# A two-layer decoder: audio keys and values are made in the delta stage and kept in DRAM, and the cross step is reordered

### Which function is being tuned?

```python
# delta layer, per chunk of tokens (H=16 heads of D=8)
Ui    = inv(I + tril(Bi @ KiT, -1)) @ (Vi - Bi @ W_t)
W_new = W_t + KiT @ Ui
O_i   = Qi @ W_avg * a + Qi @ W_t * c + T_mat * (Qi @ KiT) @ Ui
# second cross attention (H=16 heads of D=64, INNER=1024)
out = softmax(q @ k_text.T + rel_k) @ v_text + rel_v terms
    + (1 + tanh(alpha)) * softmax(q @ k_image.T) @ v_image
    + (1 + tanh(beta))  * softmax(q @ k_audio.T) @ v_audio
# k_audio = context[audio] @ Wk_ap, v_audio = context[audio] @ Wv_ap, one set per sequence
```

### Which lines change?

A new block, `solve_and_average`, takes the place of the four blocks of the delta stage ahead of `project_out`. VectorE's and GpSimd's arithmetic in it is the same, with the temporaries in one arena; beside it TensorE transposes the audio context of every sequence, makes the keys (8 pairs x 3 fills of 512 columns) and the values (2 halves x 12 fills of 512 columns), ScalarE empties the eight PSUM banks into staging tiles, and SyncE stores these to two DRAM tensors of 100.7 MB each. The cross stage loads keys and values of each pair from there. Its step has another order on TensorE, ScalarE and VectorE. The transposed maxima go through a fill bank. GpSimd adds the weights in pieces of up to four key tiles to four partial sums in two buffers, and TensorE adds the four in the matmul for the denominators.

```diff
@@ new block in the delta stage @@
+    fills = [("ct", 0, i) for i in range(3)]
+    for b in range(B):
+        fills += [("k", b, p, i) for p in range(HP) for i in range(3)]
+        if b + 1 < B:
+            fills += [("ct", b + 1, i) for i in range(3)]
+        fills += [("v", b, h, t) for h in range(2) for t in range(AT)]
...
+    kst = [c.sb(f"kst{i}", [P, 512]) for i in range(KEY_SLOTS)]          # KEY_SLOTS = 3
+    vst = [c.sb(f"vst{i}", [P, 4, 4, P]) for i in range(2)]
+    bank = [c.ps(f"bank{i}", [P, 512]) for i in range(KV_BANKS)]         # KV_BANKS = 8
...
+            if f[0] == "k":
+                sp.wait_ge(kv_sb, n + 1)
+                sp.dma_start(T["keys"][b, p, :, 512 * i:512 * i + 512], kst[slot][:, :]).then_inc(keys_out[slot], 16)
...
+                sp.dma_start(T["values"][b, 4 * h:4 * h + 4, :, (t - 3) * P:(t + 1) * P].rearrange("a p n -> p a n"),
+                             vst[slot][:, :, :, :].rearrange("p a t n -> p a (t n)")).then_inc(values_out[slot], 16)
...
+                mm = nc.tensor.matmul(out[:, :], wk[:, p * P:(p + 1) * P],
+                                      ctxT[b % 2][:, 4 * i:4 * i + 4, :].rearrange("p t n -> p (t n)"), start=True, stop=True)
...
+                mm = nc.tensor.matmul(out[:, :], ctxT[b % 2][:, t, :], wv[:, 512 * h:512 * h + 512], start=True, stop=True)
...
+            nc.scalar.activation(dst, src, ACT.Copy).then_inc(kv_sb, 1)
+            if f == ("v", ROOT_BATCH, 1, AT - 1):                        # ROOT_BATCH = 13
+                root()
@@ TensorE, one step of the cross stage @@
                 if lead:
-                    scores(nb, np_, 0)
-                    scores(nb, np_, 1)
-                    make(b, values[0])
+                    for g in range(3):
+                        scores(nb, np_, g)
                 if is_real(nq - 2):
-                    denominators(nq - 2)
+                    denominators(nq - 2, np_)
+                if main:
+                    make(b, *EARLY.get(p, []))
                 if lead:
-                    scores(nb, np_, 2)
-                    make(b, values[1])
-                    scores(nb, np_, 3)
-                    make(b, values[2])
-                    scores(nb, np_, 4)
-                    make(b, *keys[0])
-                    scores(nb, np_, 5)
-                    make(b, *keys[1])
+                    for g in range(3, SGROUPS):
+                        scores(nb, np_, g)
                 if main:
                     attend(b, p, 0)
-                make(b, *small)
+                    make(b, *LATE.get(p, []))
                 if lead:
-                    turn_max(nq)
-                    make(b, *keys[2])
-                    spread_max(nq)
+                    make(b, ("mx", np_))
+                    spread_max(b, np_, nq)
                 if main:
                     attend(b, p, 1)
@@ TensorE, denominators @@
-                pe.wait_ge(totals, q + 1)
-                for o in range(2):
-                    rows = slice(CD * o, CD * o + CD)
-                    mm = nc.tensor.matmul(ps_u[rows, 1, :], ones[:, 0:CD], total[:, o, :], start=True, stop=True,
+                pe.wait_ge(parted, PARTS * (q + 1))
+                for i in range(4):
+                    for o in range(2):
+                        rows = slice(CD * o, CD * o + CD)
+                        mm = nc.tensor.matmul(ps_u[rows, 1, :], ones[:, 0:CD], part[p % 2][:, o, i, :],
+                                              start=(i == 0), stop=(i == 3), skip_group_check=True)
@@ ScalarE, one step @@
                 ahead(0)
+                ahead(1)
                 weigh(0, 0)
-                ahead(1)
+                ahead(2)
                 weigh(0, 1)
-                if lead:
-                    keep(b, values[0])
                 if is_real(q - 1):
                     invert_denominators(q - 1)
-                ahead(2, values[1])
+                if main:
+                    keep(b, *EARLY.get(p, []))
                 ahead(3)
                 weigh(1, 0)
...
                 ahead(4)
+                ahead(5)
                 weigh(1, 1)
...
@@ GpSimd @@
-                            adds = [(sums, tiles[:, 0:2, :], tiles[:, 2:4, :])]
-                            adds += [(sums, sums, tiles[:, kt:kt + 2, :]) for kt in (4, 6)]
+                            adds = [(sums, tiles[:, 0:4, :], tiles[:, 4:8, :])]
                         else:
-                            adds = [(sums, sums, tiles[:, 8:10, :]), (sums[:, 0, :], sums[:, 0, :], tiles[:, 10, :]),
-                                    (sums[0:LAST, 1, :], sums[0:LAST, 1, :], tiles[0:LAST, 11, :])]
+                            adds = [(sums[:, 0:3, :], sums[:, 0:3, :], tiles[:, 8:11, :]),
+                                    (sums[0:LAST, 3, :], sums[0:LAST, 3, :], tiles[0:LAST, 11, :])]
...
-                nc.gpsimd.tensor_tensor(total[:, :, :], part[:, :, 0, :], part[:, :, 1, :], ALU.add).then_inc(totals, 1)
@@ VectorE, one step @@
                 ahead(3)
-                lower(1, 1)
                 ahead(4)
                 ahead(5)
+                lower(1, 1)
                 if main:
                     between(b, p)
                 if lead:
-                    query_maxima(nb * HP + np_)
+                    keep(b, ("mx", np_))
```

More of the change, by code:

```diff
@@ L1473 @@
 LC = 8
 BLOCKS = S // LC
-def solve_blocks(nc, c, stack, k, v, kb):
-    NB = NG * BLOCKS
[L1481 to L1504, removed]
@@ L1507, in recurrence @@
[L1507 to L1551, removed]
@@ L1554, in average, with context_fills, solve_and_average, carve @@
-def average(nc, T, const, c, stack, k, q, u, o):
-    ident, ident16, causal16, ones, eps = const
+KV_BANKS = 8
+KEY_SLOTS = 3
+ROOT_BATCH = 13
+def context_fills():
+    fills = [("ct", 0, i) for i in range(3)]
[4 more added lines that the diff above has]
+        fills += [("v", b, h, t) for h in range(2) for t in range(AT)]
+    return fills
+def solve_and_average(nc, T, const, c, k, q, v, kb, eta):
+    ident, ident16, causal16, ones, eps = const
+    NB = NG * BLOCKS
+    u, o = v, kb
+    arena = c.sb("arena", [P, 22016])
+    def carve(at, *shape):
+        n = 1
+        for e in shape:
+            n *= e
+        names = "abcde"[:len(shape)]
+        return arena[:, at:at + n].rearrange(f"p ({' '.join(names)}) -> p {' '.join(names)}",
+                                             **{x: e for x, e in zip(names, shape)})
+    sq = carve(0, 2, DW, GT)
+    ev = carve(8192, DW, GT)
+    norm = carve(12288, 2, GT)
+    ee = carve(13312, GT)
+    dots = carve(0, NB, LC, LC)
+    t = carve(4096, NB, LC, DW)
+    ts = carve(8192, DW, NB, LC)
+    total = carve(12288, 2, DW, NB)
+    w = carve(0, NG, DW, DW)
+    p = carve(128, NG, LC, DW)
+    dw = carve(256, NG, DW, DW)
+    t1 = carve(512, NG, LC, DW, DW)
+    t2 = carve(1536, NG, DW, DW, LC)
+    a = [carve(4096 * i, DW, GT) for i in range(3)]
+    fade = carve(13824, 2, DW * NG, S)
@@ L1576, in average, with key_slot @@
     act_own = c.sem("act_own")
-    block = c.block()
+    weights_in = c.sem("weights_in")
+    weights_ready = c.sem("weights_ready")
+    ctx_in = [c.sem(f"ctx_in{i}") for i in range(3)]
+    kv_ps = c.sem("kv_ps")
+    kv_sb = c.sem("kv_sb")
+    keys_out = [c.sem(f"keys_out{i}") for i in range(KEY_SLOTS)]
+    values_out = [c.sem(f"values_out{i}") for i in range(2)]
+    fills = context_fills()
+    at_fill = {f: n for n, f in enumerate(fills)}
+    block = c.block()
+    def key_slot(b, p, i):
+        n = (b * HP + p) * 3 + i
+        return n % KEY_SLOTS, n // KEY_SLOTS
@@ L1579, in _, with value_slot, load_context @@
+    def value_slot(b, h, t):
+        n = (b * 2 + h) * (AT // 4) + t // 4
+        return n % 2, n // 2
     @block.sync
     def _(sp):
+        def load_context(b, i):
+            if b:
+                sp.wait_ge(kv_ps, at_fill["ct", b - 1, i] + 1)
+            lo = TI + 512 * i
+            full = 4 if i < 2 else 3
+            sp.dma_start(cs[:, 4 * i:4 * i + full, :], T["ctx"][b, lo:lo + full * P].rearrange("(t p) d -> p t d", p=P))\
+                .then_inc(ctx_in[i], 16)
+            if i == 2:
+                sp.dma_start(cs[0:LAST, AT - 1, :], T["ctx"][b, CTX - LAST:CTX]).then_inc(ctx_in[i], 16)
+                sp.dma_start(cs[LAST:P, AT - 1, :], T["ctx"][b, CTX - (P - LAST):CTX]).then_inc(ctx_in[i], 16)
+        for dst, src in ((wk[:, :], T["cross_ka"]), (wv[:, :], T["cross_va"]), (gains[:, :], T["gains"])):
+            sp.dma_start(dst, src).then_inc(weights_in, 16)
+        for i in range(3):
+            load_context(0, i)
@@ L1581, in _ @@
         sp.dma_start(coef[:, :, :], T["coef"]).then_inc(coef_in, 16)
         sp.dma_start(rms[:, :], T["rms"]).then_inc(coef_in, 16)
+        for n, f in enumerate(fills):
+            if f[0] == "ct" and f[1] + 1 < B:
+                load_context(f[1] + 1, f[2])
+            if f[0] == "k":
+                _, b, p, i = f
+                slot, _ = key_slot(b, p, i)
```

(120 more changed lines are left out.)

354 lines of the change are left out of this document (155 added, 199 removed).

### Where does the old version spend its time?

How to read it: one execution, slowest core, us unless ns; L and a number is a source line. 1 busy time by engine, 2 the same in 40 slices (tenths; PEclk the granted TensorE clock), 3 DMA queues, 4 the chain that set the end, 5 groups by cost and what they waited for, 6 DMA issues and landing times. The chain is left out here.

```text
span 7198.3 us, 99810 instructions
## 1 busy us (share of the span) xinstructions
PE 5256.0 (73%) x32914; PEld 3589.3 (50%) x32914; DVE 4268.1 (59%) x5019; ACT 3254.6 (45%) x5357; POOL 2697.5 (37%) x1959
## 2 busy tenths in 40 slices
PE   6777799958100037888888888888888888885898
PEld 3444688847100034555555555555555555554576
DVE  7888544434898955556555655565556555654212
ACT  4555444411000005555555555555555555552334
POOL 4444100000002824555555555555555555553000
PEclk8888899979555568999999999999999999996899
DMA  0000000020000011000000000000000000000000
GB/s 16 7 8 8 19 9 11 8 76 30 0 0 2 0 43 40 25 11 23 17 25 11 22 18 25 11 20 20 25 11 20 20 25 11 20 15 18 12 9 15
DMA packets 255912, 127.00 MB, mean 18 GB/s; under 512 B 143610, under 2 KB 248530, under 8 KB 253266
## 3 DMA queue, kind: packets, MB, share of 16 engines
q1 hardware_dynamic: 255569, 122.27, 6.2%
HBM read 71.52 MB, written 50.72 MB: 17 GB/s over the span
## 5 line engine op out<-in xcount | busy, mean ns | idle before, releaser
L2477 POOL TENSOR_TENSOR cross_part<-cross_part,cross_sT 128x512 f32<-128x512 f32 (+2 forms) x1280 | 1345.9, 1056 | 150.2 <-ACT cross_sT L2375 69.9
L2196 PE MATMUL cross_ps_s<-cross_qT,cross_kT 64*128 64x256 f32 x6144 | 888.2, 417 | 328.0 <-ACT cross_sT L2367 213.5
L2367 ACT ACTIVATE cross_sT<-cross_ps_s 128x1024 f32<-128x1024 f32 x768 | 781.7, 1018 | 589.4 <-PE cross_ps_s L2196 589.4
L2563 DVE TENSOR_TENSOR cross_sT<-cross_sT,cross_ps_m 128x2048 f32<-128x2048 f32 (+1 forms) x512 | 884.3, 1748 | 135.2 <-PE cross_ps_m L2216 135.2
L2546 DVE TENSOR_TENSOR cross_run<-cross_run,cross_ps_s 128x1024 f32<-128x1024 f32 x512 | 623.7, 1218 | 539.8 <-ACT cross_sT L2367 537.4
L2196 PEld LDWEIGHTS cross_ps_s<-cross_qT,cross_kT 64*128 64x128 f32 x6144 | 571.1, 195 | 643.9 <-DVE cross_run L2546 372.1
L2477 POOL TENSOR_TENSOR cross_part<-cross_sT 128x512 f32<-128x512 f32 x256 | 325.7, 1272 | 1474.9 <-ACT cross_sT L2375 1457.3
L2375 ACT ACTIVATE cross_sT<-cross_sT 128x2048 f32<-128x2048 f32 (+1 forms) x512 | 758.8, 1482 | 163.5 <-DVE cross_sT L2563 146.6
L2232 PE MATMUL cross_ps_u<-cross_sT,cross_v 128*64 128x256 f32 (+1 forms) x6144 | 765.9, 401 | 5.4 <-DVE cross_oT L2568 5.4
L1696 PE MATMUL dout_ps<-dout_w,delta_o 128*128 x512 | 63.3, 288 | 792.4 <-DMA dout_w<-in_delta_out_dram 782.8
L2232 PEld LDWEIGHTS cross_ps_u<-cross_sT,cross_v 128*64 128x64 f32 (+1 forms) x6144 | 439.5, 144 | 338.1 <-issue 164.9
(11 more groups left out here) (362 smaller groups left out, 9943.8 us busy)
## 6 DMA issues: line engine op xcount, KB each, us to landing
skew_rel_dram<-cross_skew SPq DMA_DIRECT2D x16, 1632.0 KB, 5.5
cross_cs<-in_ctx_dram SPq DMA_DIRECT2D x16, 704.0 KB
cross_skew<-skew_rel_dram SPq DMA_DIRECT2D x16, 616.0 KB, 4.7
skew_prob_dram<-cross_pcat SPq DMA_DIRECT2D x16, 616.0 KB, 5.5
ffn_w<-in_ffn_w_dram SPq DMA_DIRECT2D x32, 256.0 KB, 2.9
experts_w<-in_moe_w_dram SPq DMA_DIRECT2D x16, 256.0 KB, 3.0
dproj_wpad<-in_delta_w_dram SPq DMA_DIRECT2D x1, 3000.0 KB, 10.2
cross_pcat<-skew_prob_dram SPq DMA_DIRECT2D x16, 152.0 KB, 3.9
```

The lines of the kernel that those rows point to most:

```text
L2196: mm = nc.tensor.matmul(ps_s[g % 2][:, o, i, :], kT[p % 2][rows, kt * P:(kt + 1) * P], qT[rows, p, :], start=True, stop=True)
L2367: nc.scalar.activation(sT[p % 2][:, :, SG_T * g:SG_T * g + SG_T, :], ps_s[g % 2][:, :, :, :], ACT.Copy)\
L2477: nc.gpsimd.tensor_tensor(dst, left, right, ALU.add).then_inc(parted, 1)
L2563: nc.vector.tensor_tensor(tiles, tiles, bc(ps_m[:, o, :], 1, hi - lo), ALU.add).then_inc(shifted, 1)
```

### How fast was the old version?

| what | value |
|---|---|
| profiled execution, its own time | 7200.04 us |
| its span | 7198.3 us |
| mean granted TensorE clock | 0.878 |
| TensorE busy (matmul), whole span | 5256.0 us, 73% |
| VectorE busy | 4268.1 us, 59% |
| ScalarE busy | 3254.6 us, 45% |
| GpSimd busy | 2697.5 us, 37% |
| moved by DMA | 127.00 MB, mean 18 GB/s |
| busy in 456 us of the cross stage (3456 to 3912 us): TensorE, VectorE, ScalarE, GpSimd | 384.35, 267.59, 266.35, 253.38 us |
| granted clock and GB/s in that stretch | 0.94, 20 GB/s |
| busy in 100 us of the delta stage (1900 to 2000 us): TensorE, VectorE, ScalarE, GpSimd | 0.00, 97.22, 0.00, 0.00 us |

### What happened to the run time?

Faster: a run takes 2.5% less time than it did.

The kernel after the change takes 7021.28 us (median of 4 runs, 7014.22 to 7025.77), the kernel before 7202.7 us (median of 4). The ratio is 0.9749, with a 95% interval of 0.9732 to 0.9766: faster by 2.5%, or 181 us. The forecast was 6650 us, a gain three times as large, and the time lies outside its range (6480 to 6860 us).

What follows compares the result with a forecast made beforehand. No engine was taken as full in the cross stage; a step's chain through TensorE, ScalarE and VectorE set its time. From 7205 us, minus 600 (cross steps), plus 60 (delta stage), gave 6665; some prologue goes too: 6650 us, between 6480 and 6860.

Steps and rivals of the forecast that it cites:

- the delta stage's cost: Delta stage, where TensorE sat idle for 783 us: with the fills it becomes about 840 us, 60 us longer.
- 6.9 us of TensorE time a step: Cross stage: projections leaving TensorE's queue, 55.7 us for values and 55.5 us for keys in 456 us.
- added 1.9 us: Cross stage, TensorE: three more pairs of matmuls for the denominators, 10.4 us becoming about 42 in 456 us.
- with the old durations: Cross step: new order walked through as a chain of about 21 us plus small fills, giving 23.8 us a step.
- The 2 to 4 us for the small fills: Cross step: allowance added to the chain of about 21 us to reach 23.8 us a step.
- the 23.8 forecast: Cross step after the change: 23.8 us, 4.7 us less than before, or 600 us over 128 steps.
- The step's length at the start: Cross step before the change: 28.5 us, from 384 value-matmul records, 24 a step, so 16 steps in 456 us.
- GpSimd's sums end nothing: Cross stage: GpSimd's sums become shorter, but nothing ends with them; no saving given.
- 1.2 us for a fill of keys: Delta stage: 256 KB transfer landing in about 3 us over three slots, plus 0.6 us copy; 450 us for 384 fills.
- the 0.87 us forecast for TensorE's part: Delta stage: one fill's time on TensorE, from 0.217 us per 256-column pass; all fills take 710 us.
- The way to slower: Delta stage: stores reach only 87 GB/s, taking 2300 us instead of 783; kernel near 8120 us. Chance of slower 0.06.

### Why was the prediction wrong: the direction and the size of the delta stage's cost held, the cross step did not?

**What made the kernel faster.** The kernel gained 2.5%, from 7202.7 to 7021.28 us, and three parts make this up. The cross stage begins 76 us later. In it the new order of ScalarE's and VectorE's queues brings the gain: with the old order put back the kernel took 7286.83 us, 265 us more. What is left of the change there, the projections made elsewhere, TensorE's new order and GpSimd's wide sums, gains nothing as it stands: with the old order a step (one pair of heads) took 29.8 us, before the change 29.6. What the new order gains with the projections still in the step was not run.

**Why the removed work gained so little, which is the main cause of the miss.** The forecast took 6.9 us of TensorE time a step away, added 1.9 us, and walked through the new order "with the old durations". This step failed: the durations were not the old ones. The projections had stood in TensorE's pauses. Without them TensorE waits idle for VectorE's running maximum (52.0 us in 456 us, 9.7 before) and for the reduced maxima (41.3 us, 15.3 before), and behind part of the pauses the granted clock is 1.2 GHz: it was 0.50 for eight score matmuls behind a pause of 3.52 us, and 0.66 for the 32 matmuls behind them, which took 5.47 us instead of 3.67. The Trainium skill, page "TensorE: Matmul & The Clock Gate", Part 1, describes a gate that halves the array's clock when TensorE has been idle; these traces agree, with 1.14 us before and 2.08 us after for the same eight score matmuls. In the mean of 456 us the granted clock was 0.89 where it had been 0.93 to 0.96. These matmuls are on the chain: the scores of the next pair, which every maximum waits for, stand behind them. With the pauses filled by matmuls whose products nothing reads, the clock rose to 0.98 and the kernel took 6771.98 us, 249 us less. The same filling took 160 us off the kernel with the old order (7286.83 to 7126.77 us).

Not all of the 249 us is the clock's. Where the loop over the sequences goes back to its start, TensorE begins the next scores late, and the trace shows nothing that it waits for ("issue"). The rows have the us in total, the times, and the longest: before the change; after it; after it with loads of a twelfth; after it with the pauses filled.

```profile
PE cross_ps_s L2196 <- issue: 30.4, 13, 2.6
PE cross_ps_s L2298 <- issue: 80.9, 13, 6.5
PE cross_ps_s L2301 <- issue: 65.0, 13, 6.0
PE cross_ps_s L2301 <- issue: 29.4, 13, 2.6
```

The change brought 50 us of this wait, and the filled pauses took 51 us of it away. It is on the chain: with loads of a twelfth the wait became 1.2 us shorter each time, and the one step of eight that holds it 1.3 us (32.3 to 31.0, from the first running maximum of this step to that of the next), while the other seven changed by at most 0.4 us. So 190 to 200 of the 249 us go with the clock, which at 0.98 was also higher than before the change. Why the wait at the loop's edge grew stays open; the forecast had no term for it.

**The 2 to 4 us for the small fills.** The forecast lumped what stands behind the last maximum. In one step of eight the new order put ScalarE's text exponential (2.68 us) behind the pair's last exponential and two fills. VectorE's sums waited 5.42 us for it, and the reduction of the maxima stood behind them in VectorE's queue. With that exponential moved ahead, on top of the filled pauses, the kernel took 6677.22 us, another 95 us less. The two together, 344 us, bring the kernel within 27 us of the forecast of 6650 us. In part this is luck. A step then took 25.0 us, not the 23.8 forecast, and 4.6 us less than before the change, where 4.7 were forecast; and it took useless matmuls and a clock (0.99) higher than that of before. So the saving walked through was about right in size only for a TensorE at nearly full clock, with the loop's edge as before and without that inversion.

**The step's length at the start.** The forecast put a step of before at 28.5 us, from the count of records in one stretch; from first to last score it was 29.6. Its sum goes by the saving alone, so little of the miss comes from this.

**GpSimd's sums end nothing.** No run separates them. In the trace GpSimd's busy time fell by 611 us and it waited for ScalarE's exponentials for longer than before (168.6 us in 456 us, then 250.2 us), so nothing shows that it ended anything in either kernel.

**The delta stage: right in size, wrong in its reason.** The forecast said 60 us longer, because the fills would last 840 us and the stores of the keys would slow them, to 1.2 us for a fill of keys. The cross stage began 76 us later. ScalarE's timeline of the kernel after around the end of the stage:

```profile
2462.69 2.07 ACT L1643 ACTIVATE dkv_vst<-dkv_bank 128x512 f32<-128x512 f32 x4 [1.85 <-DMA values_dram<-dkv_vst]
2465.46 2.06 ACT L1643 ACTIVATE dkv_vst<-dkv_bank 128x512 f32<-128x512 f32 x4 [0.70 <-DMA values_dram<-dkv_vst]
2577.31 3.62 ACT L1624 ACTIVATE dkv_arena<-delta_kb 128x4096 f32<-128x4096 f32 x1 [109.78 <-POOL delta_kb L1576]
```

The fills of fourteen sequences (717 of 816) were done 605 us after the first projection, 0.84 us each, close to the 0.87 us forecast for TensorE's part. A key tile landed in 2.0 us in the median, not 3, so the stores of the keys did not slow the fills. Then ScalarE, whose queue holds the root of the averages at that place, waited 109.78 us for GpSimd, and the last 99 fills ran behind it until 2675 us, when VectorE's own chain had ended at 2600 us. By 0.84 us each they would have ended near 2551 us had ScalarE not waited. That most of the 76 us would vanish with the root behind the last fill is read from this trace and was not tried. (Two slips of the forecast's working change nothing: 384 fills at 1.2 us are 461 us, not 450, and 1632 KB in 5.5 us are 304 GB/s in the KB that give its 87 GB/s.)

**The loads.** The forecast gave the 201 MB read back in the cross stage no price. With loads of a twelfth of the size the kernel took 7004.57 us against 7021.28, and the intervals of the two ratios overlap: the omission cost at most some 17 us.

**The way to slower.** Stores at 87 GB/s were the forecast's way to a slower kernel. In the slices that hold nothing but this stage the DMA moved 309 to 316 GB/s.

### What carries over to other kernels?

Work that fills an engine's pauses may be what keeps that engine fast. Before taking it away, look at what stands behind each pause it leaves, and price the chain at the clock that such a pause leaves behind; one run that fills the pauses with useless matmuls tells about how much of a stage is clock, once the waits that it shortens besides are taken off (51 of 249 us here). And where queues are in order, a long instruction of a side branch belongs ahead of the instruction that waits longest, and an instruction that waits long for another engine does not belong into a queue that still has work of its own (109.78 us of ScalarE's time here; the other place was not tried).

### What did the runs show of the hardware that was not expected?

- Adding 154 records of useless matmuls to each sequence, TensorE's busy time rose from 5407.3 to 5708.7 us and the kernel became 249 us faster.
- At the edge of the loop over the sequences, 13 times, TensorE's first scores start 6.2 us in the mean behind the last product of the previous step; before the change 2.3 us. With loads of a twelfth it was 5.0 us, with the pauses filled 2.3 us. The Trainium skill, page "Runtime: NRT & Kernel Launch", section "Instruction fetch mechanics", says that a taken branch out of the prefetched pages costs a fetch by DMA before execution goes on; the traces have transfers of 16 KB of the instruction queue around the edge, in all kernels, and none shows that TensorE waits for one. Why the change lengthened the wait and the filled pauses shorten it stays open.
- While the delta stage stored 256 KB and 1024 KB at a time and TensorE, VectorE and ScalarE worked, DMA moved 309 to 316 GB/s in full slices, the loads of the context included. The issues on the page: count, KB each, median us to landing.

```profile
keys_dram<-dkv_kst SPq DMA_DIRECT2D x384, 256.0 KB, 2.0
values_dram<-dkv_vst SPq DMA_DIRECT2D x96, 1024.0 KB, 4.1
```
